# Results of a routed expert layer: sent to their tokens by indirect stores, tile by tile, in place of gathers by token

**Trace summary.** How to read it: one execution, slowest core, us unless ns; L and a number is a source line. 1 busy time by engine, 2 the same in 40 slices (tenths; PEclk the granted TensorE clock), 3 DMA queues, 4 the chain that set the end, 5 groups by cost and what they waited for, 6 DMA issues and landing times. The chain is left out here.

```text
span 835.3 us, 13914 instructions
## 1 busy us (share of the span) xinstructions
PE 762.8 (91%) x4674; PEld 488.2 (58%) x4674; DVE 476.3 (57%) x1161; ACT 381.3 (46%) x714; POOL 242.9 (29%) x203
## 2 busy tenths in 40 slices
PE   3999999989999999999899997999995959999975
PEld 3878777745555555555455443475663747777643
DVE  5634447856665666666566126376866416644176
ACT  5211221026666666656465638346465534444011
POOL 6000031362324343434333012033533630000571
PEclk9999999969999999999999999999998879999988
DMA  9644776570445788888972144343533239994374
GB/s 322 243 172 163 263 240 196 183 178 6 106 95 106 145 167 150 166 153 178 247 141 69 27 135 115 123 151 124 202 142 145 76 79 226 310 213 103 95 248 186
DMA packets 108257, 133.44 MB, mean 160 GB/s; under 512 B 51296, under 2 KB 70368, under 8 KB 107168
## 3 DMA queue, kind: packets, MB, share of 16 engines
q1 hardware_dynamic: 86208, 106.84, 45.0%
q0 software_dynamic: 15728, 19.73, 11.4%
q10 hardware_dynamic: 6256, 6.03, 2.1%
HBM read 84.53 MB, written 50.59 MB: 162 GB/s over the span
## 5 line engine op out<-in xcount | busy, mean ns | idle before, releaser
L1203 DVE CUSTOM_DVE_ANT_0 ps<-ps,alibi 128x1024 f32<-128x1024 f32 (+7 forms) x256 | 191.7, 776 | 110.3 <-PE ps L1611 83.6
L1007 ACT ACTIVATE probs<-ps,key_bias 128x512 f32<-128x512 f32 (+3 forms) x384 | 193.7, 583 | 130.5 <-PE ps L1687 89.1
L857 POOL TENSOR_SCALAR alibi<-rel_b,slp 128x1024 f32<-128x1024 f32 x32 | 91.1, 2847 | 260.1 <-DVE rowmax L1203 174.6
L1703 PE MATMUL ps<-probs,ones 128*32 128x512 f32 (+3 forms) x768 | 147.1, 504 | 0.0
L1703 PE MATMUL ps<-probs,v_st 128*32 128x512 f32 (+3 forms) x672 | 127.7, 501 | 0.2 <-ACT raw L1027 0.2
L1611 PE MATMUL ps<-k_st,q_st 96*128 96x512 f32 (+3 forms) x288 | 98.4, 396 | 5.1 <-DVE rowmax L1203 4.5
L1680 PE MATMUL ps<-q_st,k_st 98*128 98x512 f32 (+3 forms) x288 | 79.3, 362 | 4.8 <-ACT probs L1007 4.1
L1611 PEld LDWEIGHTS ps<-k_st,q_st 96*128 96x128 f32 x288 | 47.4, 189 | 52.8 <-DVE rowmax L1203 34.6
L1821 PE MATMUL ps<-xsT,w13r 128*128 128x256 bf16 (+1 forms) x552 | 66.2, 277 | 9.5 <-DMA xsT<-rows_by_expert 9.5
L1821 PEld LDWEIGHTS ps<-xsT,w13r 128*128 (+1 forms) x552 | 57.0, 107 | 20.9 <-issue 10.8
L1703 PEld LDWEIGHTS ps<-probs,v_st 128*32 128x32 f32 x672 | 33.9, 110 | 59.3 <-issue 26.7
(11 more groups left out here) (186 smaller groups left out, 1315.6 us busy)
## 6 DMA issues: line engine op xcount, KB each, us to landing
qk_split<-qk_out SPq DMA_DIRECT2D x32, 512.0 KB, 3.3
q_st<-qk_split SPq DMA_DIRECT2D x36, 256.0 KB, 4.3
k_st<-qk_split SPq DMA_DIRECT2D x36, 256.0 KB, 6.5
results_by_tile<-ro ACTq DMA_DIRECT2D x23, 256.0 KB, 3.6
w13r<-in_w POOLq DMA_DIRECT2D x16, 352.0 KB, 8.1
x_a<-in_x SPq DMA_DIRECT2D x4, 1024.0 KB, 5.9
v_rows<-v_out SPq DMA_DIRECT2D x16, 256.0 KB, 2.0
attended<-raw SPq DMA_DIRECT2D x16, 256.0 KB, 5.1
```

The costliest lines, as they stand in the source:

```text
L857: pool.tensor_scalar(alibi[h % 2][:, :], rel_b[:, :], slp[:, it % GROUPS, h:h + 1], None, ALU.mult).then_inc(b_alibi, 1)
L1007: act.activation(probs[:, v % 4, e, 0:width], ps[:, score_bank(v, e), 0:width], ACT.Exp, bias=key_bias[it % 2][:, 2 * pair + e, j - 4 * qc ...
L1203: dve.tensor_tensor_reduce(scores, scores, alibi[h % 2][:, S - width:S], 1.0, -3e38, ALU.add, ALU.max, rowmax[:, h, i:i + 1]).then_inc(b_m ...
L1703: last = pe.matmul(ps[row:row + HD, VALUE_BANK, q0 - CH * qc:CH], lhsT, probs[:, v % 4, e, 0:width], start=j == 0, stop=j == 4 * qc + 3, t ...
```

**Timings so far.**

- device time, median of 3 runs: 837.04 us (835.61 to 837.16)
- span of the profiled execution: 835.3 us
- busy PE / DVE / ACT / POOL: 762.8 / 476.3 / 381.3 / 242.9 us
- expert stage, first product's start to last copy of `ro`: 680.57 to 774.94 us
- tail (`shared_down`, `add_routed`, final layer norm): 775.14 to 835.3 us
- 23 stores of a result tile, 256 KB each, median issue to landing: 3.6 us
- 32 scatters of 128 rows to `xs_d`, median to landing: 2.4 us
- 32 gathers of 128 rows to `res_t`, median to landing: 2.8 us
- 23 transposed reads, median to landing: 4.8 us
- DMA share in 680 to 710, 710 to 735, 735 to 772 us: 0.83, 1.15, 0.63

**Computes.**

```python
scores = sigmoid(xt @ gate_w.T)
_, sel = top_k(scores + expert_bias, 2)
order = argsort(sel.reshape(-1), stable=True)
tok_idx = order // 2
routed_in = xt[tok_idx] * scores_sorted[:, None]
routed_out = grouped_swiglu(routed_in, w1, w2, w3, tokens_per_expert)   # in bfloat16
shared = silu(xt @ sw1.T) * (xt @ sw3.T) @ sw2.T
out = shared.at[tok_idx].add(routed_out)
# then x + layernorm(out)
```

**Modification.** Each row sent to `xs_d` is 32 elements wider and carries, behind its 512 values, the number of the place where its result belongs (token and choice); padding rows carry places in a spare area. In the expert stage SyncE also reads the 256 places of every tile (4 bytes from each row) into one of six buffers. GpSimd sends each finished tile to DRAM with two indirect stores of 128 rows, at those places; ahead of a tile's two stores it waits until those of the tile before have landed. ScalarE's stores and VectorE's computation of result rows fall away. In the tail SyncE reads each chunk's rows with two plain reads of 512 KB in place of GpSimd's 8 gathers.

```diff
+def places():
+
+    n, p = np.arange(2 * TT * CHUNKS)[None, :], np.arange(P)[:, None]
+    c, k, t = n // (2 * TT), n // TT % 2, n % TT
+    sent = B * S * k + CH * c + P * t + p
+    return np.concatenate([sent, SENT + p, SENT + P + p], 1).astype(np.int32)
...
+WIDE = D + 32
+SENT = 2 * B * S
+AHEAD = 6
...
-        xs_d = nc.dram_tensor("rows_by_expert", (ROWS, D), BF16, kind="Internal").ap()
-        ro_d = nc.dram_tensor("results_by_tile", (TILES * TS, D), BF16, kind="Internal").ap()
+        xs_d = nc.dram_tensor("rows_by_expert", (ROWS, WIDE), BF16, kind="Internal").ap()
+        ro_d = nc.dram_tensor("results_by_token", (SENT + TS, D), BF16, kind="Internal").ap()
...
+        sent_c = place(ctx, "sent_c", [P, 2 * TT * CHUNKS + TS // P], I32)
+        sent_t = place(ctx, "sent_t", [P, AHEAD, TS // P], U32)
...
+            ring = [place(a, f"ring{n}", [P, WIDE], BF16) for n in range(RING - 1)]
...
-            sp.wait_ge(pads_in, 16 * (E + 1))
+            sp.wait_ge(pads_in, 32 * (E + 1))
             for n in range(RING):
                 sp.wait_ge(xs_out[n], 16 * 2 * TT * CHUNKS // RING)
 
...
                 row = sp.value_load(tab_r[0:1, s:s + 1], min_val=0, max_val=ROWS - TS)
                 if s >= 3:
                     sp.wait_ge(e_first, MT * (s - 2))
-                sp.dma_start_transpose(xsT[:, s % 3, :, :], xs_d[bass.ds(row, TS), :]
+                sp.dma_start_transpose(xsT[:, s % 3, :, :], xs_d[bass.ds(row, TS), 0:D]
                                        ).then_inc(xs_in[s % 3], 16)
+                if s >= AHEAD:
+                    sp.wait_ge(ro_out[s % 2], 32 * ((s - AHEAD) // 2 + 1))
+                sp.dma_start(sent_t[:, s % AHEAD, :].bitcast(BF16).rearrange("p (h w) -> p h w", w=2),
+                             xs_d[bass.ds(row, TS), D:D + 2].rearrange("(h p) w -> p h w", p=P)
+                             ).then_inc(sent_to[s % AHEAD], 16)
...
+            res_chunks = ro_d[0:SENT, :].rearrange("(k c t p) n -> c k p t n", k=2, t=TT, p=P)
+
+            def load_results(c):
+                if c == 0:
+                    sp.wait_ge(ro_out[0], 32 * ((TILES + 1) // 2))
+                    sp.wait_ge(ro_out[1], 32 * (TILES // 2))
+                if c >= 2:
+                    sp.wait_ge(f_sum, TT * (c - 1))
+                for k in range(2):
+                    sp.dma_start(res_t[c % 2][:, k, :, :], res_chunks[c, k]).then_inc(f_rows[c % 2], 16)
 
             def store_y(c, h):
                 sp.wait_ge(f_out[h], c + 1)
...
                     load_g(s // 2 - 2)
                 if s in (10, 12):
                     load_x1(s // 2 - 5)
+            for c in range(2):
+                load_results(c)
             for c in range(CHUNKS):
+                if c + 2 < CHUNKS:
+                    load_results(c + 2)
                 for h in range(2):
...
             for e in range(E + 1):
-                pool.dma_start(xs_d[REGION * e:REGION * e + TS, :].rearrange("(h p) n -> p h n", p=P),
-                               empty[:, :, :].to_broadcast([P, TS // P, D])).then_inc(pads_in, 16)
+                pads = xs_d[REGION * e:REGION * e + TS, :].rearrange("(h p) n -> p h n", p=P)
+                pool.dma_start(pads[:, :, 0:D], empty[:, :, :].to_broadcast([P, TS // P, D])
+                               ).then_inc(pads_in, 16)
+                pool.dma_start(pads[:, :, D:D + 2],
+                               sent_c[:, 2 * TT * CHUNKS:].bitcast(BF16)
+                               .rearrange("p (h w) -> p h w", w=2)).then_inc(pads_in, 16)
...
-            pool.wait_ge(routed_in, 16 * 3 * E)
-            pool.wait_ge(ro_out[0], 16 * ((TILES + 1) // 2))
-            pool.wait_ge(ro_out[1], 16 * (TILES // 2))
-            pool.wait_ge(rows_done, CHUNKS)
-            for c in range(CHUNKS):
-                if c >= 2:
-                    wait_alone(pool, f_sum, TT * (c - 1))
-                for k in range(2):
-                    for t in range(TT):
-                        pool.indirect_dma_start(
-                            out=res_t[c % 2][:, k, t, :], out_offset=None, in_=ro_d[:, :],
-                            in_offset=bass.IndirectOffsetOnAxis(result_c[:, c, k, t:t + 1], 0)
-                            ).then_inc(f_rows[c % 2], 16)
+            for s in range(TILES):
+                wait_alone(pool, sent_to[s % AHEAD], 16 * (s // AHEAD + 1))
+                if s:
+                    wait_alone(pool, ro_out[(s - 1) % 2], 32 * ((s - 1) // 2 + 1))
+                for h in range(2):
+                    wait_alone(pool, (e_act, e_dve)[h], s + 1)
+                    pool.indirect_dma_start(
+                        out=ro_d[:, :],
+                        out_offset=bass.IndirectOffsetOnAxis(sent_t[:, s % AHEAD, h:h + 1], 0),
+                        in_=ro[:, s % 2, h, :], in_offset=None).then_inc(ro_out[s % 2], 16)
...
                     if n >= RING:
                         act.wait_ge(xs_out[n % RING], 16 * (n // RING))
-                    act.activation(ring[n % RING][:, :], y_c[c % 3][:, t, :], ACT.Copy,
+                    act.copy(ring[n % RING][:, D:].bitcast(I32),
+                             sent_c[:, n:n + 1].to_broadcast([P, (WIDE - D) // 2]))
+                    act.activation(ring[n % RING][:, 0:D], y_c[c % 3][:, t, :], ACT.Copy,
                                    scale=weight[:, c, k, t:t + 1]).then_inc(c_xs, 1)
 
...
                 for s in range(TILES):
                     for m in range(MT):
                         n, r = MT * s + m, MROWS[m]
-                        if m == 1 and s >= 2:
-                            expert_store(s - 2)
                         act.wait_ge(e_first, n + 1)
...
-                expert_store(TILES - 2)
                 expert_out(TILES - 1)
-                expert_store(TILES - 1)
-
-            def expert_store(s):
-                act.wait_ge(e_act, s + 1)
-                act.wait_ge(e_dve, s + 1)
-                act.dma_start(ro_d[TS * s:TS * (s + 1), :].rearrange("(h p) n -> p h n", p=P),
-                              ro[:, s % 2, :, :]).then_inc(ro_out[s % 2], 16)
 
             def expert_out(s):
                 act.wait_ge(e_down, 2 * s + 1)
                 if s >= 2:
-                    act.wait_ge(ro_out[s % 2], 16 * (s // 2))
+                    act.wait_ge(ro_out[s % 2], 32 * (s // 2))
                 act.copy(ro[:, s % 2, 0, :], ps[:, 2 * s % 4, :]).then_inc(e_act, 1)
...
-            def result_rule():
-
-                cc.link(dve, dve.tensor_tensor(firsts[:, 0, 0, :], ends[:, 0, :], heldby[:, 0, :],
-                                               ALU.subtract))
...
-            def result_rows(c):
-                wide = [P, TT, E]
-                cc.link(dve, dve.tensor_tensor(row_c[:, 0, :, :], rank_c[:, c, 0, :, :],
...
-                    if s == 4:
-                        result_rule()
-                    if 4 <= s < 4 + CHUNKS:
-                        result_rows(s - 4)
...
-                    dve.wait_ge(ro_out[s % 2], 16 * (s // 2))
+                    dve.wait_ge(ro_out[s % 2], 32 * (s // 2))
...
-                pe.wait_ge(f_rows[c % 2], 16 * 2 * TT * (c // 2 + 1))
+                pe.wait_ge(f_rows[c % 2], 16 * 2 * (c // 2 + 1))
```

More of the change, by code:

```diff
@@ L83, in constants @@
         "upper": np.where(k < q, np.float32(1), np.float32(0)),
+        "places": places(),
     }
@@ L243, in build @@
 def build(nc, x_in, wqkv, bqk, bv, wp, bp, gate, fold, w1, w3, w2, sw1, sw3, sw2, eb,
-          rel, pos, slp_in, ident_in, future_in, lists_in, upper_in, out):
+          rel, pos, slp_in, ident_in, future_in, lists_in, upper_in, places_in, out):
     ctx = ExitStack()
@@ L354, in build @@
             rank_c = place(a, "rank_c", [P, CHUNKS, 1, TT, E], F32)
-            row_c = place(a, "row_c", [P, 1, TT, E], F32)
             posf = place(a, "posf", [P, 2, TT], F32)
@@ L362, in build @@
             ends = place(a, "ends", [P, 1, E], F32)
-            firsts = place(a, "firsts", [P, 1, 1, E], F32)
-            last_from = place(a, "last_from", [P, 1, 1, E], F32)
-            moved = place(a, "moved", [P, 1, 1, E], F32)
             past = place(a, "past", [P, TILES, E], F32)
@@ L375, in build @@
             place_c = place(a, "place_c", [P, CHUNKS, 2, TT], U32)
-            result_c = place(a, "result_c", [P, CHUNKS, 2, TT], U32)
+            place(a, "to_rows", [P, 88], F32)
             y_c += [place(a, f"y_c{n}", [P, TT, D], F32) for n in range(1, 3)]
@@ L383, in build @@
             logT_c = place(a, "logT_c", [P, CH], F32)
-            ring = [place(a, f"ring{n}", [P, D], BF16) for n in range(RING - 1)]
-            place(a, "to_hole", [P, 240], F32)
+            ring = [place(a, f"ring{n}", [P, WIDE], BF16) for n in range(RING - 1)]
+            place(a, "to_hole", [P, 192], F32)
             wp_c = place(a, "wp_c", [P, DC, D], F32)
@@ L392, in build @@
             silu = place(a, "silu", [P, 2, CH], F32)
-            ring.append(place(a, f"ring{RING - 1}", [P, D], BF16))
```

(10 more changed lines are left out.)

**Outcome.** The edit cost 4.8% of the run time.

The changed kernel takes 876.77 us (median of 4 runs, 875.31 to 882.37), the kernel before 836.96 us: ratio 1.0485, 95% interval 1.046 to 1.0511, so 40 us slower. The profiled execution has a span of 880.5 us; it is the longest of the four by 4.5 us, which is to be kept in mind for sums from its rows.

What follows compares the result with a forecast made beforehand. TensorE was taken to set the pace in expert stage and tail, with GpSimd's new serial loop over that pace in the stage's first half: +9 us there, -5.5 us in the tail, +3.5 us in sum, about 840 us, range 830 to 852.

Steps and rivals of the forecast that it cites:

- its cost was put at 9 us: Expert stage: GpSimd's loop 1.1 us over the pace for 12 tiles, 13 us; two buffers hide about 4 us, 9 remain.
- the loop takes 3.7 us in quiet, which fits into the pace of 3.97 us: Expert stage, second half: first store 1.26 us, second until landed 2.4 us, 3.7 us in all, within the 3.97 us pace.
- half the bytes, so 3.8 us in the crowded half, a loop of 5.1 us for 12 tiles: Expert stage, first half: landings estimated at 3.8 us for half the bytes, loop 5.1 us, 1.1 us over the pace.
- for 12 tiles: Expert stage: the crowded first half lasts 12 tiles, each 1.1 us over the pace, 13 us before buffers hide 4 us.
- The way in which it might have turned out faster: First half: slower pace thins transfers, stores land in 3 us, buffers hide nearly all; 832 us; chance of faster 0.40.
- The gain in the tail: Tail: TensorE's 6.15 us wait for chunk 1's gathers goes; about 4 us plus up to 2 us, put at 5.5 us.
- The limit: Tail: chunk 2's product may start only when chunk 0's banks are read, at 798.1 us, so the gain is about 4 us.
- Carrying the places: Expert stage: each tile's 256 four-byte reads add to the same crowded DMA engines; no size given.

**Why the prediction was wrong.**

The forecast was slower, 840 us with a range up to 852; measured were 876.8 us against 837.0 us. The direction was right, though with a chance of 0.52 against 0.40 for faster it was hardly forecast. The mechanism was right: a loop on GpSimd in which each tile's two stores wait for the landing of the tile before. In the expert stage of the kernel before, a tile was stored every 3.97 us; this is the pace that the loop has to keep. One tile's turn of the loop was summed too short both where the DMA engines are quiet and where they are crowded, so that its cost was put at 9 us. In the profiled execution the 22 turns took 132.7 us, 45 us more than 22 times the pace, and the stage was 44 us longer.

**Main cause, shown.** The serial wait makes the kernel slower: GpSimd stands until the stores of the tile before have landed, and this turn is longer than the pace. With the wait taken away, by letting even and odd tiles store into two DRAM tensors, and with every indirect store and every extra read kept, the kernel took 839.65 us, 0.2% from the kernel before (interval -0.1 to +0.4%); the expert stage fell from 138.5 to 100.2 us, against 94.4 us before the change. That kernel reads back one of the two tensors alone, so half of the routed results are missing from its sums. So the serial wait makes about 37 of the 40 us. The stores themselves, as traffic, do not. With the wait kept and plain stores in place of the indirect ones it took 848.71 us, 12 us more than before: the wait alone costs that much, and the full 40 us come about because the stores behind it are indirect.

**The step "the loop takes 3.7 us in quiet, which fits into the pace of 3.97 us" failed.** The sum had the issue of the first store (1.26 us) and the landing of the second (2.4 us), and nothing for the time from the landing to the start of the next store. That is 0.80 us: landed at 821.40 us, next store at 822.20 us. The loop takes 4.54 us and is over the pace in quiet too: 22 turns at 0.57 us make 12.5 us. The prediction had the second half of the stage at no cost; there the 11 turns from 773.50 to 826.74 us took 4.84 us each, 9.6 us over the pace. The term could have been read from the trace of the kernel before, whose first scatter started at 576.73 us for rows that ScalarE had begun to write at 575.09 us, in about 0.71 us, which leaves 0.9 us:

```profile
575.09 2.56 ACT L1072 ACTIVATE ring<-y_c,weight 128x512 bf16<-128x512 f32 x4
576.73 1.10 POOL L921 DMA_INDIRECT rows_by_expert<-ring,place_c  x1 [6.03 <-ACT ring L1072]
...
L1072 ACT ACTIVATE ring<-y_c,weight x32: 704/707/722, 575.1 to 669.9; 128x512 bf16<-128x512 f32 x32
```

The landing of 2.4 us itself was right. The Trainium skill, "DMA: Bandwidth & Descriptors", section "Anatomy of one DMA — SWDGE (gpsimd) path", gives about 2.0 us plus the bytes over 436 GB/s for a DMA issued by GpSimd and puts most of the 2.0 us down to the receipt of the write, which no run here shows apart. For 128 KB this is an estimate of 2.3 us, with which the measured 2.4 us agrees.

**The step "half the bytes, so 3.8 us in the crowded half, a loop of 5.1 us for 12 tiles" failed.** The 256 KB stores of before had landed in 5.1 us there; the 128 KB indirect stores took 4.7 us in the median and up to 7.0 us. In the quiet half it was 2.3 us for 256 KB before and 2.4 us for 128 KB after. So the landings did not halve with the bytes; the long ones go with what else is under way at that moment. Five bulk loads (three of 1.4 MB with hidden rows of the shared expert, two of 1 MB with the residual) were each issued by SyncE 0.25 to 0.28 us ahead of a tile's first store, and these five turns took 8.3 to 9.1 us. With the five loads held back until all stores had landed, no landing took more than 4.7 us, the median was 2.6 us, and the profiled stage took 120.8 us in place of 138.5 us. In the first 11 turns (694.02 to 773.50 us) the loop took 7.2 us each, not 5.1, which is 35.8 us over the pace.

**The step "for 12 tiles" failed as well.** The crowd is not tied to a time but to tile numbers: SyncE issues the bulk loads between certain tiles. When the loop slows the tiles, the loads come later with them; the last of them was issued at 764.6 us, against 732.5 us before. And SyncE waits for the store six tiles back before it reads a tile's places, so it is released by a landing, and its load stands ahead of the next stores: read of places at 720.83, bulk load at 721.29, the tile's first store at 721.55 and its second at 722.81 us, landed 7.0 us later. With 12 buffers for the places, which removes that wait, the kernel took 869.68 us, 7 us less.

**The way in which it might have turned out faster did not occur.** It said that a slower pace thins out the transfers and so shortens the landings. The DMA share in 710 to 735 us did fall from 1.15 to 0.71, but the landings of the stage's crowded part (690 to 776 us) had a median of 4.7 us, with 5.1 us before: the mean load fell, while loads and stores still met.

**The gain in the tail was partly right.** It was put at 5.5 us: TensorE no longer waits for chunk 1's gathers, and chunk 2's product is then held only by the reading of chunk 0's banks, which in the kernel before was done 6.0 us after the first `add_routed` (798.1 against 792.1 us). The 4 us put down for this were short of the rows behind them (chunk 1's `add_routed` ended at 803.7 us, 5.6 us past 798.1), but with 2 us more for other idle time the total was near them. The limit held: in the changed kernel chunk 2's product started 6.1 us after the first `add_routed`, in the kernel before 11.1 us. The wait of 6.15 us is gone, and from the first `add_routed` to the end the changed kernel takes 38.6 us against 43.2 us, 4.6 us less. But the copies of the last tile came late, TensorE stood 6.4 us ahead of the shared product, and its matmuls then took 0.63 us each where they had taken 0.39 us, at a granted clock of 0.50 (822.4 to 827.6 us), the lower of its two levels (1.2 GHz), against 1.00 before: the shared product of chunks 0 and 1 took 19.6 us against 16.9 us. The tail as a whole gained 2.0 us. Without the serial wait it gained 4.6 us.

**Indirect against plain stores.** With plain stores of the same sizes under the same waits, which leave the results in the order of the tiles, the kernel took 848.71 us and the loop 3.18 us in quiet, below the pace. The 1.37 us more of the indirect form are 0.73 us in the second store's start (1.27 against 0.54 us), 0.42 us in its landing (2.48 against 2.06 us, the landing counted from the second store's start) and 0.22 us in the restart of GpSimd after a landing (0.80 against 0.58 us). With nothing on GpSimd waiting for their landing, the indirect stores left the stage at 100.2 us against 94.4 us.

**Carrying the places** (the wider rows and the four-byte reads) was named and put at nothing in the sum. Added alone to the kernel before, with stores and gathers untouched, it gave 844.62 us against 838.69 us, 0.6%. Which part of it costs this was not tried.

What stays open: of the 26 us by which the stage with the bulk loads held back (120.8 us) is longer than before, 12.5 us are the loop's 4.54 us. Beyond 4.54 us each, its 22 turns took another 15.9 us, part of which the buffers hid. The load of the shared weight, issued at 689.4 us, landed 6.3 us later, so it bears on the first two turns at most, which hold 4.5 of the 15.9 us. The rest falls in turns in which SyncE still read tiles (the last read of places was issued at 782.4 us), with landings of up to 4.7 us; after that every turn took 4.54 us. Whether the transposed reads or the four-byte reads lengthen the landings was not tried.

**What to carry to other kernels.**

Before a step that waits for its predecessor's landing is put into a stage, its whole turn has to be summed: every issue, the landing of the last transfer, and the restart of the issuing engine after the wait; if that is not clearly below the stage's pace, the wait sets the pace, even on an engine that is busy for a fraction of the time. Landings have to be taken as measured in the crowded part of the stage, up to their maximum, and not scaled by bytes, and one has to look for loads that are released by the same event as the store. Where the wait only orders writes to one destination, a second destination removes it. Here that was worth 37 us of 40, in a kernel that read only one of the two destinations back; what reading both costs was not measured.

**What the runs showed of the hardware.**

- An indirect store on GpSimd's queue started 0.80 us after the landing that it waited for and 0.78 us after a copy that it waited for; a plain store 0.58 us.
- Two indirect stores of 128 rows started 1.27 us apart, two plain ones 0.54 us.
- With the mean DMA share falling from 1.15 to 0.71, single landings of 128 KB took up to 7.0 us beside a load of 1.4 MB; without such loads in the stage the longest was 4.7 us.
- After 6.4 us without work TensorE's matmuls of 128x512 took 0.63 us in place of 0.39 us for the next 5.7 us, at a granted clock of 0.50. In the kernel before the same followed the wait of 6.15 us for the gathers: the 8 matmuls of chunk 1's `add_routed` took 3.60 us, those of chunk 0's 1.90 us.
